# Attention maxima over 1024 columns in one pair of PSUM banks, in place of two halves of 512 in two banks

### Which function is being tuned?

```python
q, k, v = heads(x @ Wq.T + bq), heads(x @ Wk.T + bk), heads(x @ Wv.T + bv)
scores = jnp.einsum('bhnd,bhmd->bhnm', q, k) / math.sqrt(D)
scores = jnp.where(adjacency[:, None, :, :] == 0, -jnp.inf, scores)
w = jax.nn.softmax(scores, axis=-1)
out = jnp.einsum('bhnm,bhmd->bhnd', w, v)
```

### What does the change do?

The halves' two buffers become one pair of banks: TensorE writes both halves of a tile and signals once, VectorE reduces 1024 columns in one instruction, and TensorE writes the next tile when that instruction is done. A combine of the two halves' maxima (L831) is left out. The places where TensorE makes these scores move from each of the first 32 slots (a half each) to slots 1 and 4 of all eight rounds (a tile each).

```diff
-MXN = MX0 + (H - GH) * T * 2
+MXN = MX0 + (H - GH) * T
...
-                            for n in range(2):
-                                u = MX0 + (((grp - 1) * GH + hh) * T + t) * 2 + n
-                                dve.wait_ge(mx_full.sem, mx_full.of(g, u + 1))
-                                apart(dve)
-                                V.tensor_tensor_reduce(
-                                    out=junk[:, 0, n * HALF:(n + 1) * HALF], in0=ps[:, MXB + n, :],
-                                    in1=mb[:, t, n * HALF:(n + 1) * HALF], scale=1.0, scalar=-HUGE, op0=ALU.add,
-                                    op1=ALU.max, accum_out=mxp[:, n, hh, t:t + 1]).then_inc(mx_used.sem, 1)
-                ch = Chain(ch_m, g, 4 * grp)
-                neg, r = mneg[:, 0, :, :], mneg[:, 1, :, :]
-                dve.wait_ge(mx_used.sem, mx_used.of(g, MX0 + grp * GH * T * 2))
-                V.tensor_tensor(neg, mxp[:, 0, :, :], mxp[:, 1 if grp else 0, :, :], ALU.max).then_inc(ch.sem, 1)
-                dve.wait_ge(ch.sem, ch.next())
+                            u = MX0 + ((grp - 1) * GH + hh) * T + t
+                            dve.wait_ge(mx_full.sem, mx_full.of(g, u + 1))
+                            apart(dve)
+                            V.tensor_tensor_reduce(
+                                out=junk[:, 0, :], in0=banks(MXB), in1=mb[:, t, :], scale=1.0, scalar=-HUGE,
+                                op0=ALU.add, op1=ALU.max, accum_out=mxp[:, 0, hh, t:t + 1]).then_inc(mx_used.sem, 1)
+                ch = Chain(ch_m, g, 3 * grp)
+                neg, r = mxp[:, 0, :, :], mneg[:, 1, :, :]
+                dve.wait_ge(mx_used.sem, mx_used.of(g, MX0 + grp * GH * T))
...
             def next_scores(g, grp, v):
 
-                h, t, n = grp * GH + v // (2 * T), v // 2 % T, v % 2
-                u = MX0 + (grp - 1) * GH * T * 2 + v
-                if v % (2 * T) == 0:
+                h, t = grp * GH + v // T, v % T
+                u = MX0 + (grp - 1) * GH * T + v
+                if t == 0:
                     pe.wait_ge(stacked[h].sem, stacked[h].of(g, STACK_DMAS * 16))
                 if v == 0:
                     pe.wait_ge(m3_ready.sem, m3_ready.of(g, h))
-                if u >= MX0 + 2:
-                    pe.wait_ge(mx_used.sem, mx_used.of(g, u - 1))
-                M(ps[:, MXB + n, :], stackq[0:KQ, h, t * P:(t + 1) * P], stackk[0:KQ, h, n * HALF:(n + 1) * HALF],
-                  start=True, stop=True).then_inc(mx_full.sem, 1)
+                if u >= MX0 + 1:
+                    pe.wait_ge(mx_used.sem, mx_used.of(g, u))
+                for n in range(2):
+                    last = M(ps[:, MXB + n, :], stackq[0:KQ, h, t * P:(t + 1) * P],
+                             stackk[0:KQ, h, n * HALF:(n + 1) * HALF], start=True, stop=True)
+                last.then_inc(mx_full.sem, 1)
...
                 def maxima(grp, slot):
-                    if slot < GH * T * 2:
-                        next_scores(g, grp + 1, slot)
+                    if slot % SLOTS in (1, 4):
+                        next_scores(g, grp + 1, slot // SLOTS * 2 + slot % SLOTS // 4)
```

More of the change, by code:

```diff
@@ L279, in build @@
         mx_used = count("mx_used", MXN)
-        ch_m = count("ch_m", NG * 4)
+        ch_m = count("ch_m", NG * 3)
         m_ready = count("m_ready", NG)
@@ L965, in mask @@
                 if not_first(g):
-                    act.wait_ge(mx_used.sem, mx_used.before(g, MXN - 2 * (T - 1 - t)))
+                    act.wait_ge(mx_used.sem, mx_used.before(g, MXN - (T - 1 - t)))
                 act.wait_ge(adjm_loaded[t % 2].sem, adjm_loaded[t % 2].of(g, 16 * (t // 2 + 1)))
```

### Where does the old version spend its time?

How to read it: one execution, slowest core, us unless ns; L and a number is a source line. 1 busy time by engine, 2 the same in 40 slices (tenths; PEclk the granted TensorE clock), 3 DMA queues, 4 the chain that set the end, 5 groups by cost and what they waited for, 6 DMA issues and landing times.

```text
span 2954.3 us, 38958 instructions
## 1 busy us (share of the span) xinstructions
PE 2089.8 (71%) x11050; PEld 998.0 (34%) x11050; DVE 2158.3 (73%) x6509; ACT 1012.5 (34%) x1129; POOL 1625.4 (55%) x1608
## 2 busy tenths in 40 slices
PE   0000677967789676977689676977679676987798
PEld 0000452325422452325422353325422343334323
DVE  8633587878787888877787788878887756755563
ACT  1000222542246322553235421553235421562154
POOL 4777765774377734774377743775366743720000
PEclk9999976988689776988779876997779876997799
DMA  5456434643367334653377333754266323740010
GB/s 172 98 63 49 87 57 89 60 111 67 54 95 112 85 47 77 68 105 75 45 102 96 91 58 60 82 104 82 39 100 67 101 32 49 85 72 1 18 27 8
DMA packets 121927, 213.45 MB, mean 72 GB/s; under 512 B 41508, under 2 KB 67240, under 8 KB 121704
## 3 DMA queue, kind: packets, MB, share of 16 engines
q0 software_dynamic: 51200, 104.96, 33.2%
q1 hardware_dynamic: 61288, 72.35, 7.9%
q10 hardware_dynamic: 9216, 33.56, 3.1%
HBM read 176.75 MB, written 8.39 MB: 63 GB/s over the span
## 4 chain that ended last, share of the span: by engine, by line
PE 49%; DVE 25%; issue 13%; POOL 5%; ACT 4%; DMA 3%; DVEq 1%; SPq 0%; ACTq 0%; POOLq 0%
PE ps L1270 7%; PE ps L1373 6%; PE ps L1336 6%; PE ps L1360 6%; PE ps L1362 6%; POOL rows L423 5%; PE ps L1283 3%; DMA adjm<-in_adj 3%; DVE junk L816 2%; DVE rows L639 2%; PE ps L1285 2%; ACT U L1053 2%; PE ps L1322 2%; PE ps L1220 1%; DVE junk L720 1%
## 5 line engine op out<-in xcount | busy, mean ns | idle before, releaser
L423 POOL DMA_INDIRECT rows<-hscr,idx x1600 | 1624.2, 1015 | 985.5 <-issue 944.2
L1053 ACT ACTIVATE U<-ps 128x1024 f32<-128x1024 f32 x512 | 520.8, 1023 | 439.5 <-PE ps L1362 433.0
L824 DVE CUSTOM_DVE_ANT_0 junk<-ps,mb 128x512 bf16<-128x512 f32 x768 | 510.9, 691 | 146.0 <-PE ps L1336 139.0
L1360 PE MATMUL ps<-U 99*128 99x512 bf16 x1024 | 412.0, 402 | 38.6 <-ACT U L1039 35.8
L1362 PE MATMUL ps<-mT,identbig 128*128 128x512 fp8e4 x1024 | 410.4, 401 | 0.0
L1336 PE MATMUL ps<-U 96*128 96x512 bf16 x768 | 305.1, 399 | 25.5 <-DVE mxp L824 17.5
L639 DVE TENSOR_TENSOR rows<-rows 128x1536 f32<-128x1536 f32 (+2 forms) x192 | 209.2, 1089 | 138.2 <-DMA rows<-hscr,idx 121.0
L1373 PE MATMUL ps<-U,vaug 128*17 128x512 f32 x2048 | 272.4, 604 | 34.1 <-ACT U L1053 33.6
L1270 PEld LDWEIGHTS ps<-haug,U 128*128 128x128 f32 x2048 | 275.6, 209 | 3.7
L1270 PE MATMUL ps<-haug,U 128*128 128x131 f32 x2048 | 274.8, 294 | 0.0
L753 DVE SCALAR_TENSOR_TENSOR U<-U,dcs,ps 128x1024 f32<-128x1024 f32 x128 | 163.3, 1279 | 123.8 <-PE ps L1285 86.3
(11 more groups left out here) (172 smaller groups left out, 2761.9 us busy)
## 6 DMA issues: line engine op xcount, KB each, us to landing
adjm<-in_adj ACTq DMA_DIRECT2D x64, 512.0 KB
adjk<-in_adj SPq DMA_DIRECT2D x64, 512.0 KB, 6.0
rows<-hscr,idx POOLq DMA_INDIRECT x1600
U<-parts SPq DMA_DIRECT2D x768, 32.0 KB
x<-in_x SPq DMA_DIRECT2D x8, 512.0 KB, 6.2
hscr<-hA SPq DMA_DIRECT2D x8, 512.0 KB, 3.7
out_x<-U SPq DMA_DIRECT2D x8, 512.0 KB, 3.8
U<-ones SPq DMA_DIRECT2D x64, 6.0 KB
```

The lines of the kernel that those rows point to most:

```text
L423: pool.indirect_dma_start(out=rows[:, t % 2, k * C:(k + 1) * C], out_offset=None, in_=hscr[par][:, :], in_offset=bass.IndirectOffsetOnAxis ...
L824: V.tensor_tensor_reduce(out=junk[:, 0, n * HALF:(n + 1) * HALF], in0=ps[:, MXB + n, :], in1=mb[:, t, n * HALF:(n + 1) * HALF], scale=1.0, ...
L1053: A.activation(PT3[:, n % 2, 2 * m:2 * m + 2, :], ps[:, 2 * m:2 * m + 2, :], ACT.Exp).then_inc(p_ready.sem, 1)
L1360: M(o, stackk[0:KS, h, k * P:(k + 1) * P], stackq[0:KS, h, ih * HALF:(ih + 1) * HALF], start=True, stop=False)
```

### How long did it take before?

| what | value |
|---|---|
| time, median of 3 runs | 2952.01 us (2950.41 to 2955.69) |
| profiled execution, its own time | 2956.15 us |
| its span | 2954.3 us |
| busy: TensorE matmul, VectorE, ScalarE, GpSimd | 2089.8, 2158.3, 1012.5, 1625.4 us |
| weight loads of the later groups' maxima (L1336), idle before them | 306.7 us, of which 248.3 us for VectorE's maxima (L824) |
| maxima of the later groups (L824), VectorE, 768 halves | 510.9 us busy, 146.0 us idle before |
| exponentials (L1053), ScalarE, 512 of 1024 columns | 520.8 us busy |
| start to start of 512-column matmuls in a run without waits | 0.22 us |

### What was predicted before the run?

TensorE and VectorE were taken to bound the maxima together. 8 us a group, 24 us a graph for three groups, less about 8 us at the mask load, net 16 us, times eight graphs: 128 us, so 3,080 us, range 3,030 to 3,120.

### Did it help?

Change in run time: +5.8%.

The changed kernel took 3,123.62 us (median of 4 runs, 3,113.3 to 3,130.16), the kernel before 2,952.16 us on the same chip: a ratio of 1.0575, interval 1.0548 to 1.0601. It is slower by 171 us and lies 3.6 us above the top of the range.

A forecast was written before the change was run, and what follows sets the result against it.

The forecast's parts named there:

- the price of a group: Attention of each head group: longer rounds (5.4 us) and the later last maximum together cost 8 us, 24 us a graph.
- the turn of the pair and the round: Maxima's bank pair: 2.07 us from pair to pair, TensorE stalls 0.75 us, a round takes 4.45 us, not 3.93 us.
- VectorE's other work now holds the next group: At a group's end: neighbour fold and normalisation, formerly beside the last rounds, now hold the next group's maxima.
- the 8 us a graph given back by the mask load: Mask load, for which ScalarE was said to wait 8.67 us: it takes about 8 us a graph off the loss.
- the saving on VectorE: Maxima on VectorE: one 1,223 ns reduction replaces two halves of 1,382 ns, saving 61 us over 384 tiles.
- The opposite outcome named in the prediction: TensorE's stall hides in waits for ScalarE, mask load swallows the shifts; VectorE's saving counts: 2,925 us; chance of faster 0.05.

### Why was the prediction right about the side and too low?

The kernel got slower by 171 us, where 128 us were forecast, and ended at 3,123.62 us, just above a range that went to 3,120 us. The step that failed is the price of a group: the prediction put the longer rounds and the later end of the maxima at 8 us for each group, and they measured 10.2 us.

**The main cause.** A group's sixteen tiles of maxima took 24 to 29 us from first to last before the change and take 34 to 38 us after it (a phase, below); summed over three groups and eight graphs that is 245 us more. VectorE goes through its program in order: one group's maxima, then its part of the next graph's layer 0, then the next group's maxima, for which TensorE's attention must wait. So the length of these phases goes straight into the time. About 79 us of the 245 were given back outside them, which leaves 166 us, the difference of the two profiled spans (2954.3 and 3120.6 us). Two things in the change stretch the phase. With one pair of banks, write, read and release follow one another, 2.04 us a tile: with the wide reductions and the pair, but a tile at every second of the first 32 slots as early as before, the kernel still took 3,095.74 us. And with a tile at slots 1 and 4 of all eight rounds the tiles come in uneven steps and end with the last round: with halves in two alternating banks at these places the kernel took 3,068.34 us. With the same halves and places, but TensorE writing a tile only when both halves of the tile before had been read, and VectorE starting only when both halves were written, it took 3,142.33 us: 74 us for one buffer in place of two. The pair or the places alone bring most of the loss, and they overlap.

**Right: the turn of the pair and the round.** The prediction had 2.07 us from pair to pair where TensorE has little of its own to do, a wait of 0.75 us there, and a round of 4.45 us in place of 3.93 us. Measured were 2.03 us, which less six matmuls of 0.22 us leaves a wait of 0.71 us, and a round of 4.43 us. The forecast was built from starts seen in the trace before: the second matmul 0.22 us behind the first, VectorE 0.54 us behind a matmul's start, and the reading of 1.22 us. The Trainium skill, "PSUM — Partial Sum Buffer", section "PSUM bank collisions raise a hardware error", says that TensorE's writes and VectorE's reads of one bank must be kept apart by semaphores. That is why the wait can't simply be left out; no run here tried it.

**Wrong in size: the 8 us for each group's longer rounds and later end.** The prediction compared the length of a whole attention, 30.2 with 35.6 us, and added some 2.6 us because the last maximum comes at the group's end and VectorE's other work now holds the next group. What counts in VectorE's line is the distance from the first to the last maximum. After the change that is eight steps of 2.03 us, seven of 2.40 us (the first round has no weighted sums) and a reading of 1.2 us, 34.3 us, and the last graph's phases, which no other work disturbs, were 34.4 to 34.5 us; before it they were 24.3 to 25.5 us. In the other graphs TensorE's work for the next graph's layer 0 lengthened one step of a phase to 3.45 us (a pair of halves there took 0.3 us longer before), and the third phases began at a lower clock (last section). That is 10.2 us a group and not 8, 30.6 us a graph over all (245 / 8) in place of 24 us. That VectorE's other work now holds the next group was right: in the last two graphs, which have no layernorm between the phases, the gaps fell from 8.0 us to 5.0 to 5.8 us, while in the others they stayed at 10.1 to 10.4 us and went from 8.0 or 8.2 to 7.8 us.

**Right in part: the 8 us a graph given back by the mask load.** Given back were 9.9 us a graph (79 / 8), some 4.5 us of them by the load, an estimate from the rows and times below. So the 8 us lay near the sum in part by luck. The 8.67 us that the prediction read as ScalarE's wait were the transfer's share of the chain; ScalarE waited 3.21 us before and 2.10 us after. But ScalarE's copy of the row maxima stands behind that load, and TensorE behind the copy: it stood idle 4.25 us there before and 0.86 us after. From the last maximum to this copy it was 9.2 us on average before and 2.3 us after in the seven graphs that load a next mask, and 5.4 and 1.8 us in the last, which loads none. So about 3.5 us came back because 1.6 of the eight rounds no longer stand behind the last maximum, and 3.3 us from the load. The load's wait had a second price: the fourth group's attention, from the start of that copy to the start of its last evacuation, took 33.4 us before and 30.9 us after in the fifth graph. Over its first 4 us TensorE's granted clock was 0.50 before, behind the idle 4.25 us, and is 1.00 now; in the last graph this attention took 27.8 us in both kernels. Over all graphs the copy comes 52 us sooner (24 us of it from the load), the fourth attentions are 12 us shorter, and the gaps 12 us: 76 of the 79 us. The other 3 us were not traced.

**Right: the saving on VectorE does not decide the time.** VectorE was busy 41 us less with the maxima (510.9 to 470.1 us). Against the same discipline and places with two narrow reductions, the wide one, with the combine left out, was worth 19 us (3,142.33 to 3,123.62 us), so it is a help, but a small one beside what its buffer costs. The opposite outcome named in the prediction, in which TensorE's stall hides in its waits for ScalarE, did not occur: TensorE's idle time for these maxima rose from 17.5 to 141.8 us ahead of its matmuls, and with their weight loads from 265.8 to 365.6 us.

### What carries over to other kernels?

Before two small buffers are joined into one large one, write down the whole turn of the large one (write, delay to the reader, read, release) and compare it with the work that the writer has in between; a reader that is faster per element is no help while the writer must wait for it. Where an engine runs phases and other work in program order, price a change by the time from a phase's first to its last item, and spread the items by time and not by slot numbers: one half at a time over all eight rounds took 3,003.69 us, the same halves two at a time 3,068.34 us. And read a transfer's stretch in the chain beside the idle time of the engine that needs it, and then look at what stands behind that engine: here 3.21 us of ScalarE's wait were 4.25 us of TensorE's.

### What did the runs show of the hardware that was not expected?

With the layernorm, about 7 us of VectorE's work in each of six graphs, moved from between the phases to behind the last one, the kernel took 3,055.92 us in place of 3,123.62 us, 11.3 us for each of these graphs (68 / 6). The surplus goes with TensorE's clock. In the changed kernel TensorE stands idle for 5.2 us while VectorE finishes its other work, and then starts the phase slowly. The windows view of the changed kernel, 12 us from the start of the second phase (the granted clock is the third figure from the end):

```profile
1614.50:1618.50 4.00, 2.67 (x7) 1.07 (x8) 2.47 (x4) 0.00 (x0) 3.08 (x4) 0.56 0.20 54
1618.50:1622.50 4.00, 4.00 (x16) 0.77 (x15) 1.23 (x2) 1.02 (x1) 3.00 (x4) 0.59 0.22 53
1622.50:1626.50 4.00, 3.44 (x21) 1.19 (x19) 2.46 (x4) 2.22 (x3) 2.86 (x4) 1.00 0.28 44
```

The same stretch with the layernorm moved:

```profile
1571.70:1575.70 4.00, 2.98 (x17) 1.00 (x19) 2.46 (x4) 3.00 (x4) 2.83 (x3) 1.00 0.13 33
1575.70:1579.70 4.00, 3.44 (x19) 1.02 (x14) 2.46 (x4) 1.86 (x3) 3.08 (x4) 1.00 0.19 53
```

For the first 8 us of the phase the clock averaged 0.56 and 0.59, mostly the lower of its two levels, 1.2 GHz, and the phase took 37.6 us; with the shorter gap it was 1.00, 2.4 GHz, in these 8 us (in the gap itself it averaged 0.70), and the phase took 35.4 us. A stall of 5 us thus cost some 2 us more after it was over. The Trainium skill, "TensorE: Matmul & The Clock Gate", section "What's actually happening", says that the clock is held back by default and released by activity; this trace agrees, with a granted clock of 0.56 behind the idle stretch and 1.00 from 8 us on.

The slow start of the second phase is not new: there the clock was 0.55 and 0.60 over the first 8 us in the kernel before too, behind 2.6 us idle, and 0.88 over the phase. New is the third: over it the clock was 1.00 before and 0.91 after, and it grew by 12.6 us (25.3 to 37.9 us), where the first two grew by 9.1 and 9.2 us. With the layernorm moved its clock was 1.00 again and it took 35.7 us. So some 2 us a graph of the change's cost is clock in the third phase, an estimate from these rows, about as much as the change won back in the fourth group's attention.
